# The down projection of a ternary feed-forward layer computed per pair of token tiles with Strassen's seven products

### Which function is being tuned?

```python
def reference(x, w_qkv, w_out, w_gate, w_up, w_down):
    x = layernorm(x + attention(x, w_qkv, w_out))     # 16 heads of 64, rotary, causal
    x = layernorm(x + ffn(x, w_gate, w_up, w_down))
    return x

def _weight_quant(w):
    scale = 1.0 / jnp.clip(jnp.mean(jnp.abs(w)), 1e-05)
    return jnp.clip(jnp.round(w * scale), -1.0, 1.0) / scale
def _act_quant(x):
    scale = 127.0 / jnp.clip(jnp.max(jnp.abs(x), axis=-1, keepdims=True), 1e-05)
    return jnp.clip(jnp.round(x * scale), -128.0, 127.0) / scale
def _bitlinear(x, w):
    return jnp.einsum('bsi,oi->bso', _act_quant(x), _weight_quant(w))
def ffn(x, w_gate, w_up, w_down):                     # 1024 -> 4096 -> 1024
    gate = silu(_bitlinear(x, w_gate))
    return _bitlinear(gate * _bitlinear(x, w_up), w_down)
```

### What was edited?

Two token tiles (2p, 2p+1) and the two halves of the inner and of the output dimension are seen as 2x2 blocks. Seven products, each of one 128 x 2048 left operand and one 2048 x 512 weight block (16 matmuls), take the place of the eight block products (128 matmuls) of a pair. The left operands are f16 integers: two are blocks as they come from the transposing DMA, five are sums or differences of two blocks that VectorE makes (mix). Of the seven weight operands two are ternary blocks and five are sums or differences that GpSimd makes, once, in fp8; all are stored to DRAM (d_td), and every product's 1 MB is loaded again for every pair, into one of three buffers (TS). The products go between the chunks of gate and up, and into three PSUM banks in turn; VectorE adds each into one or two quarters of the result (read: 12 per pair, where before there were 4). The last two pairs' products come after the last chunk. The work of quantizing x and h in tiles 5 and later takes the places that it had in tiles 1 to 4.

```diff
+    d_td = nc.dram_tensor("tds", [8, 128, 7 * 1024], FP8, kind="Internal").ap()
...
-        TD = at("TD", o_V, [128, 32, 1024], FP8)
...
+        TS = [at("TS", o_V + i * 8 * K, [128, 16, 512], FP8) for i in range(3)]
+        tdst = [at("tdst", o_V + i * 9 * K, [128, 9 * 1024], FP8) for i in range(2)]
+        hq = at("hq", o_V + 24 * K, [128, 8, 512], F16)
...
+        AQ = [[at("AQ", o + i * 4 * K, [128, 16, 128], F16) for i in range(n)] for o, n in ((o_E, 5), (o_xT, 7))]
+        AQ[0] += [at("AQ", o_tail + (16 + 4 * i) * K, [128, 16, 128], F16) for i in range(2)]
...
-        hqT = at("hqT", o_LR, [128, 32, 128], BF16)
...
+        SLOT_OF = (2, 3, 1, 0, 5, 6, 4)
+        A_OF = (0, 3, 4, 5, 1, 2, 6)
+        A_NEED = (1, 2, 5, 6, 7, 9, 8)
+
+        GOES = (((0, 1, 1), (1, 1, 1)), ((0, 0, 1), (1, 0, 1)), ((0, 0, 1), (1, 1, 1)), ((0, 0, -1), (0, 1, 1)),
+                ((0, 0, 1),), ((1, 0, 1), (1, 1, -1)), ((1, 1, 1),))
+        READS = [sum(len(g) for g in GOES[:k]) for k in range(8)]
+        S_BANKS = (AV[0], AV[1], SU)
...
+        def prods_after(t, n):
+
+            p = (t - LAGD) // 2
+            if t < LAGD or n % 2 == 0:
+                return []
+            if t == LAGD:
+                return {3: [(0, 0)], 5: [(0, 1)], 7: [(0, 2), (0, 3)]}.get(n, [])
+            if t % 2 == 0:
+                return [(p, n // 2)]
+            return [(p, 4 + n // 2)] if n < 7 else []
...
-            def down(t, dst, last):
-                order = [(kc, hf) for kc in range(32) for hf in range(2)]
-                if last:
-                    order = [(kc, hf) for hf in range(2) for kc in range(32)]
-                for kc, hf in order:
-                    if kc == 0:
-                        if t == 0:
-                            sy.wait_ge(s_ao, 32)
-                        elif t < NT - LAGD:
-                            sy.wait_ge(s_ev, 2 * (t - 1) + hf + 1)
-                        elif t == NT - LAGD:
-                            sy.wait_ge(s_sg, 8 * NT)
-                        else:
-                            sy.wait_ge(s_ev, 2 * (t - 2) + hf + 1)
-                    if kc % 8 == 0:
-                        sy.wait_ge(s_hT, 4 * t + kc // 8 + 1)
-                    if kc % 2 == 0:
-                        sy.wait_ge(s_td, kc // 2 + 1)
-                    ins = e.matmul(dst[hf], hqT[:, kc, :], TD[:, kc, hf * 512:(hf + 1) * 512],
-                                   start=(kc == 0), stop=(kc == 31))
-                    if kc % 8 == 7 and hf == 1:
-                        ins.then_inc(s_dn, 1)
-                    elif kc == 31:
-                        ins.then_inc(s_dh, 1)
-
-            for t in range(NT + LAGD):
-                td = t - LAGD
-                if t < NT:
-                    if t + 2 < NT:
-                        outproj(t + 2, 0, range(8))
-                    for n in range(8):
-                        gate_up(t, n)
-                        if n == 1 and t + 2 < NT:
-                            outproj(t + 2, 1, range(8))
-                    if td >= 0:
-                        down(td, AV, False)
+            def product(p, k):
+                y = 7 * p + k
+                sy.wait_ge(s_A, 9 * p + A_NEED[k])
+                sy.wait_ge(s_ts_in[y % 3], 16 * (y // 3 + 1))
+                if y < 2:
+                    sy.wait_ge(s_ao, 32)
+                elif y == 2:
+                    sy.wait_ge(s_ln, 32)
                 else:
-                    down(td, AV if (t - NT) % 2 else G, td == NT - 1)
+                    sy.wait_ge(s_wa, READS[7] * ((y - 3) // 7) + READS[(y - 3) % 7 + 1])
+                for kc in range(16):
+                    ins = e.matmul(S_BANKS[y % 3], AQ[p // 7][A_OF[k]][:, kc, :], TS[y % 3][:, kc, :],
+                                   start=(kc == 0), stop=(kc == 15))
+                ins.then_inc(s_prod, 1)
+
+            for t in range(NT):
+                if t + 2 < NT:
+                    outproj(t + 2, 0, range(8))
+                for n in range(8):
+                    gate_up(t, n)
+                    if n == 1 and t + 2 < NT:
+                        outproj(t + 2, 1, range(8))
+                    for p, k in prods_after(t, n):
+                        product(p, k)
+            for p in (NPAIR - 2, NPAIR - 1):
+                for k in range(7):
+                    product(p, k)
...
-            def hconv(t, g):
-                if t:
-                    sy.wait_ge(s_dn, 4 * (t - 1) + g + 1)
-                on(e.tensor_scalar(hqT[:, g * 8:(g + 1) * 8, :].rearrange("p a b -> p (a b)"),
-                                   hraw[:, g * 8:(g + 1) * 8, :].rearrange("p a b -> p (a b)"), -RND16, None,
-                                   ALU.add), s_hr[g], 16 * (t + 1)).then_inc(s_hT, 1)
...
+            def to_int(p, i):
+                A = flat(AQ[p // 7][i])
+                on(e.tensor_scalar(A, A, -RND16, None, ALU.add), s_hr[i + 4 * (p // 7)], 32 * (p % 7 + 1)).then_inc(s_A, 1)
+
+            def mix(p, k):
+
+                a, b, c, d, x5, x6, x7 = [flat(A) for A in AQ[p // 7]]
+                if k in (2, 3, 6) and p in range(1, 7):
+                    sy.wait_ge(s_prod, 7 * (p - 1) + k + 1)
+                if k == 2:
+                    ins = on(e.tensor_tensor(x5, a, d, ALU.add), s_A, 9 * p + 2)
+                elif k == 3:
+                    ins = on(e.tensor_tensor(x6, a, b, ALU.add), s_A, 9 * p + 3)
+                elif k == 4:
+                    ins = on(e.tensor_tensor(b, b, d, ALU.subtract), s_A, 9 * p + 6)
+                elif k == 6:
+                    ins = on(e.tensor_tensor(x7, c, a, ALU.subtract), s_A, 9 * p + 4)
+                else:
+                    ins = on(e.tensor_tensor(c, c, d, ALU.add), s_A, 9 * p + 8)
+                ins.then_inc(s_A, 1)
+
+            def read(p, k):
+
+                for i, (tok, hf, sign) in enumerate(GOES[k]):
+                    t = 2 * p + tok
+                    y = half(yr[p % 2][tok], hf)
+                    sy.wait_ge(s_yr[2 * (p % 2) + tok], 16 * (p // 2 + 1))
+                    b = before_read(k, (tok, hf))
+                    if b:
+                        sy.wait_ge(s_wa, READS[7] * p + b)
+                    on(e.scalar_tensor_tensor(y, S_BANKS[(7 * p + k) % 3], (dsc if sign > 0 else ndsc)[:, t:t + 1], y,
+                                              ALU.mult, ALU.add), s_prod, 7 * p + k + 1).then_inc(s_wa, 1)
+                for i, (tok, hf, sign) in enumerate(GOES[k]):
+                    if not any((tok, hf) == g[:2] for m in range(k + 1, 7) for g in GOES[m]):
+                        t = 2 * p + tok
+                        link(on(e.bn_stats(cols2(t, 6 * hf, 6), half(yr[p % 2][tok], hf)),
+                                s_wa, READS[7] * p + READS[k] + i + 1))
...
+            a, z = NPAIR - 2, NPAIR - 1
+            to_int(a, 1)
+            to_int(a, 2)
+            mix(a, 2)
+            mix(a, 3)
+            norm2(2 * a - 1)
+            read(a, 0)
+            mix(a, 4)
+            mix(a, 6)
+            read(a, 1)
+            mix(a, 5)
+            read(a, 2)
+            to_int(z, 0)
+            read(a, 3)
+            read(a, 4)
+            stats2(2 * a)
+            to_int(z, 3)
+            to_int(z, 1)
+            to_int(z, 2)
+            mix(z, 2)
+            read(a, 5)
+            norm2(2 * a)
+            mix(z, 3)
+            read(a, 6)
+            stats2(2 * a + 1)
+            mix(z, 4)
+            mix(z, 6)
+            read(z, 0)
+            mix(z, 5)
+            norm2(2 * a + 1)
+            for k in range(1, 5):
+                read(z, k)
+            stats2(2 * z)
+            norm2(2 * z)
+            read(z, 5)
+            read(z, 6)
+            stats2(2 * z + 1)
+            norm2(2 * z + 1)
...
+            for i in range(8):
+                B21, B22, X1, X3, X4, X6, X7, B11, B12 = [tdst[i % 2][:, s * 1024:(s + 1) * 1024] for s in range(9)]
+                sy.wait_ge(s_td, 2 * i + 2)
+                e.tensor_tensor(X1, B11, B22, ALU.add, saturate=False).then_inc(s_comb, 1)
+                e.tensor_tensor(X3, B12, B22, ALU.subtract, saturate=False).then_inc(s_comb, 1)
+                e.tensor_tensor(X4, B21, B11, ALU.subtract, saturate=False).then_inc(s_comb, 1)
+                e.tensor_tensor(X6, B11, B12, ALU.add, saturate=False).then_inc(s_comb, 1)
+                e.tensor_tensor(X7, B21, B22, ALU.add, saturate=False).then_inc(s_comb, 1)
...
+            def store_td(i):
+                sy.wait_ge(s_comb, 5 * i + 5)
+                e.dma_start(out=d_td[i], in_=tdst[i % 2][:, 1024:8 * 1024]).then_inc(s_tdst[i % 2], 16)
+
+            def load_ts(y):
+                for i in range(2):
+                    sy.wait_ge(s_tdst[i], 64)
+                if y >= 3:
+                    sy.wait_ge(s_prod, y - 2)
+                e.dma_start(out=TS[y % 3].rearrange("p (i b) c -> p i (b c)", i=8),
+                            in_=d_td.rearrange("i p (s c) -> p s i c", s=7)[:, SLOT_OF[y % 7]]
```

(197 more changed lines are left out.)

95 lines of the change are left out of this document (32 added, 63 removed).

### What does the profiler show before the change?

One profiled execution on the slowest core, in us unless ns is written; L12 is line 12 of the kernel. 1 busy time (PEld: TensorE's weight loads), 2 busy tenths in 40 slices (PEclk: granted clock), 3 DMA queues, 4 the chain that ended last, 5 costly groups with the idle time before them and its releaser, 6 DMA issues.

```text
span 1209.9 us, 22438 instructions; the slowest of 8 cores (1197.8 to 1209.9 us)
## 1 busy us (share of the span) xinstructions
PE 1121.9 (93%) x8816; PEld 512.9 (42%) x8838; DVE 703.7 (58%) x999; ACT 643.0 (53%) x815; POOL 116.4 (10%) x186
## 2 busy tenths in 40 slices
PE   3998878899889867999999999999999999999997
PEld 1443434444344433444444444444444444444443
DVE  2359786677677734587884544544544544543343
ACT  3337778898789988344444344344344344342400
POOL 3011243122231320000000000000000000000000
PEclk9999999999999999999999999999999999999999
DMA  9999989976999985657786344344343433342482
GB/s 278 319 322 331 295 267 305 324 240 204 313 302 321 289 272 148 178 149 219 216 195 153 79 122 114 88 113 113 96 118 101 96 95 98 71 104 70 99 166 75
DMA packets 152983, 225.56 MB, mean 186 GB/s; under 512 B 108144, under 2 KB 112368, under 8 KB 137520
## 3 DMA queue, kind: packets, MB, share of 16 engines
q1 hardware_dynamic: 149040, 214.28, 61.2%
q0 software_dynamic: 3840, 9.84, 2.9%
HBM read 148.19 MB, written 46.53 MB: 161 GB/s over the span
## 4 chain that ended last, share of the span: by engine, by line
PE 67%; ACT 13%; DMA 9%; DVE 3%; POOL 3%; issue 3%; SPq 1%; POOLq 0%; DVEq 0%; ACTq 0%
PE sc L775 33%; PE av L797 16%; ACT E L876 11%; PE pj L611 5%; PE pj L729 4%; PE av L704 3%; PE sc L657 3%; PE sc L797 2%; DMA ring<-wg 2%; DMA ring<-wqk 2%; POOL E L1232 2%; DMA ring<-wv 2%; PE su L704 1%; DMA ring<-wu 1%; POOL swp L1213 1%
## 5 line engine op out<-in xcount | busy, mean ns | idle before, releaser
L876 ACT ACTIVATE E<-sc,cst 128x1024 bf16<-128x1024 f32 (+1 forms) x288 | 289.8, 1067 | 37.5 <-PE sc L657 37.1
L899 ACT ACTIVATE sg<-sc,st 128x512 bf16<-128x512 f32 x128 | 87.8, 686 | 316.7 <-PE sc L775 315.7
L775 PE MATMUL sc<-TU,xqT 128*128 128x512 fp8e4 x1024 | 241.9, 379 | 1.1 <-DVE h L1121 1.0
L775 PE MATMUL sc<-TG,xqT 128*128 128x512 fp8e4 x1024 | 242.2, 379 | 0.2 <-ACT sg L899 0.2
L797 PE MATMUL av<-TD,hqT 128*128 128x512 fp8e4 x896 | 195.7, 379 | 0.0
L1121 DVE TENSOR_TENSOR h<-sc,sg 128x512 f32<-128x512 f32 x128 | 88.4, 691 | 159.1 <-PE sc L775 149.3
L611 PE MATMUL pj<-xT,wqk 128*64 128x512 bf16 (+1 forms) x928 | 132.1, 394 | 22.6 <-DVE xT L964 20.4
L775 PEld LDWEIGHTS sc<-TU,xqT 128*128 128x128 bf16 x1024 | 99.9, 98 | 122.6 <-issue 2.5
L775 PEld LDWEIGHTS sc<-TG,xqT 128*128 128x128 bf16 x1024 | 100.3, 98 | 121.7 <-issue 1.5
L797 PEld LDWEIGHTS av<-TD,hqT 128*128 128x128 bf16 x896 | 87.7, 98 | 105.7
L657 PE MATMUL sc<-QK,QK 64*128 64x512 bf16 (+3 forms) x640 | 99.5, 358 | 30.4 <-ACT E L876 26.9
(11 more groups left out here) (88 smaller groups left out, 867.0 us busy)
## 6 DMA issues: line engine op xcount, KB each, us to landing
ring<-wg SPq DMA_DIRECT2D x28, 1024.0 KB, 17.0
ring<-wu SPq DMA_DIRECT2D x28, 1024.0 KB, 10.9
ring<-wd SPq DMA_DIRECT2D x16, 1024.0 KB, 10.8
dstg<-wd SPq DMA_DIRECT2D x16, 1024.0 KB, 6.8
hqs<-hq SPq DMA_DIRECT2D x64, 256.0 KB, 3.1
ring<-wqk SPq DMA_DIRECT2D x8, 1024.0 KB, 13.3
ring<-xu SPq DMA_DIRECT2D x8, 1024.0 KB, 25.2
swp<-QK POOLq DMA_DIRECT2D x64, 128.0 KB, 8.7
```

The source lines that it names most:

```text
L775: ins = e.matmul(bank[n % 2], xqT[t % 2][:, kc, :], W[:, n, kc * 512:(kc + 1) * 512], start=(kc == 0), stop=(kc == 7))
L876: on(e.activation(E[s % NE][:, :, a:z], SC[s % 2][:, :, a:z], AF.Exp, bias=c_(4), scale=0.125), s_sc, s + 1).then_inc(s_exp, 1)
L899: on(e.activation(sg[n % 2], G[n % 2], AF.Silu, scale=col(t, 19)), s_g, i + 1).then_inc(s_sg, 1)
```

### What were the times without the change?

| | us |
|---|---|
| median of 3 runs | 1210.51 (1209.09 to 1215.67) |
| profiled execution: time | 1211.54 |
| profiled execution: span of the slowest core (core 0) | 1209.9 |
| spans of the 8 cores | 1197.8 to 1209.9 |
| TensorE busy (PE) | 1121.9 (93%), 8,816 matmuls |
| VectorE busy (DVE) | 703.7 (58%) |
| ScalarE busy (ACT) | 643.0 (53%) |
| GpSimd busy (POOL) | 116.4 (10%) |

### Did it help?

New time over old: 1.0601, so slower.

| | before | changed |
|---|---|---|
| median, us | 1209.8 (4 runs) | 1283.87 (4 runs, 1282.39 to 1287.25) |
| ratio, 95% interval | | 1.0601 (1.0575 to 1.0626) |
| profiled execution: span of the slowest core | 1209.9 | 1280.9 (core 5) |

The account below looks back on a forecast made before the run. The prediction took TensorE as the bound (busy 99.89 of a hundred us in the second phase): 1210.5 - 27.6 (matmuls saved) + 7 (start) + 12 (end) = 1202 us, range 1187 to 1227.

Parts of the forecast that it names:

- The saving: Down projection, second phase: 16 matmuls of 128 fewer per pair, 128 in all, 27.6 us, every one on the path.
- VectorE still fits: Per pair: eight more reads of 0.74 us and five sums, at most 20 us in 82 us, fit beside VectorE's existing half.
- the bound of 2.8: VectorE's sums of 2,048 columns: each at most four times the 0.69 us of a 512-column one.
- The streamed weights fit: Second phase: DMA queues were busy 0.42 of the time, so the weight loads still fit.
- Tile 4: After tile 3: five GpSimd sums, a store and a first load, about 25 us against 17 us of other work; 7 us lost.
- The end: After the last chunk: fourth product's weights issued at some 11.5 us, landing near 18, wanted at 10.4; priced at 12 us.
- strongest way to a slower kernel: Last two pairs: eleven 1 MB loads each cost 6.8 us where the product takes 3.45; 37 us, not 12; gives 1227 us.
- the rival: Last two pairs: eleven loads at full cost, 37 us, giving 1227 us; slower by over 0.5% had chance 0.24.

### Why was the prediction wrong?

The forecast was 1202 us, 1187 to 1227, faster; the changed kernel took 1283.87, slower by 6.0%. The main cause: the saved matmuls were real, 27.6 us, but where TensorE depends on newly made or freshly loaded weight operands with nothing to cover the delay, in the first five tiles and in the stretch after the last chunk of gate and up, it lost 89 us (21.1 in tiles 0 to 3, 30.7 in tile 4, 37.6 at the end). The prediction named two of the three places, priced them at 7 and 12 us, and put the third at nothing.

**The saving: right.** 128 matmuls fewer at 0.216 us are 27.6 us. In the middle of the phase it shows: a tile with 192 matmuls takes 41.4 us. TensorE's busy time fell by only 10 us (1121.9 to 1111.5, each on its run's slowest core), because after its longer waits TensorE ran at the lower of its two clocks: 77 matmuls of this phase on core 5 show 0.63 us in place of 0.38 (some 17 us in all, an estimate from twice the 0.216 us for each), and a product after such a wait took 5.3 to 6.3 us and not 3.45.

**"VectorE still fits": right in sum, wrong in timing.** The five sums of left operands took 1.21 us each, under the bound of 2.8, and VectorE is busy for 255 of 400 us between 700 and 1100 us. But TensorE waited for left operands that VectorE reached late: that is the 9.7 us lost in tiles 5 to 15, 6.0 of them in tile 14, for which the sum had no term.

**"The streamed weights fit": right in the middle, wrong at the end.** With 49 MB less to load (each weight load cut to an eighth of its bytes), tiles 5 to 15 did not change (474.1 to 473.9 us), and the end shortened by 16.1 us.

**Tiles 0 to 3: a term left out, 21.1 us.** The prediction looked at the last weight unit only and took the seven before it for free. Plain loads in place of the turns (the transposing DMAs of x and h) gave back 1.6 us. With a third staging buffer beside that, these tiles fell from 143.8 to 134.3 us: VectorE had waited for stores that SyncE issued up to 10 us after the sums were done and that took up to 13.4 us to land. With the sums on GpSimd left out as well they fell to 124.3, the time of before. The other half was thus GpSimd stretching VectorE's instructions, which took 127.8 us of these tiles beside the sums and 114.3 without: the scaling of y took 2.47 us beside the sums and 0.80 without. By the Trainium skill's page "SBUF — State Buffer", section "Who interferes with whom", the two engines share a port pair under an exclusive lock, taken among others by VectorE's single-source copies and scalings in their fast modes, and whoever comes second waits for the whole instruction. The rows agree: those forms stretch from 0.42 to 2.22 and from 0.80 to 2.47 us beside a 2.0 us sum, while the reductions stay at 0.69.

**Tile 4: priced at 7 us, measured 30.7.** The prediction added sums, a store and a load to 25 us after the end of tile 3, against 17 us of other work. The first product came 44.7 us after the first gate matmul of tile 4, where the 72 matmuls ahead of it take 15.5 (on the slowest core). The sums were faster than priced (10.5 us for five, not 13.5). What it left out is the queue: SyncE issued the last store 14 us after it could go, behind eight turns. Plain loads in the turns' place gave back 7.8 us, the store ahead of the loads of h and the first weight loads in the midst of them another 8.5, the sums left out 4.4. Some 10.6 us are left; in the trace of that last kernel TensorE is idle for 8.1 us of this tile, 6.6 of them for the landing of the first weights, and pays some 2.3 us at the lower clock. So even with the queue mended the store and the load, one after the other, are longer than the work beside them.

**The end: priced at 12 us, measured 37.6.** The mechanism was named (the fourth product's weights behind the last tile's quantizing), its size was not. They were issued 24.2 us after the last chunk, not 11.5, because eight turns of h, at 1.2 to 2.2 us of queue time each, and a wait of 4.7 us for a store of h to land stood ahead too; the product started 18.3 us later than TensorE could have taken it. Another 19.3 us went in the ten products after it, with weight loads behind an output store that had to land. From 87.3 us with plain loads for the turns, a better order of issue alone gave 79.4 us, an eighth of the bytes alone 71.2, and both, with the sums left out too, 62.2. The two costs add, and bytes are the larger: a load of 1 MB takes 8 us to land while a product takes 3.45, and each load that is issued late shows all of it. With the order mended it is no shorter: one took 15.35 us.

The prediction's strongest way to a slower kernel was eleven loads at their full 6.8 us, 37 us in all. The end came to that size, but by luck: half of it was lost before the fourth product could start, by late issue, and the ten products after it lost 1.9 us each and not 3.4. With its 1227 us the rival still missed by 57, for want of the loss in the first five tiles.

With the order mended, the sums left out and an eighth of the bytes the kernel was level with the one before (ratio 1.0006, 0.9987 to 1.0026). Tile 4, tiles 5 to 15 and the end still lose 10.6, 9.6 and 7.5 us there, in sum 27.7 us, as much as the algorithm saves. So even with most of the cost of making and moving the operands taken away, the saving was spent on waits.

### What carries over to other kernels?

When TensorE has no gap, a saving of 2% of its work is easily lost to the first uncovered chain of make, store and load (30.7 us in one tile here). Price such a chain at each end of the stage where nothing runs beside it, with the queue that issues it read entry by entry, in program order, at each entry's own issue time and its waits. A stream that fits as a mean rate must also fit where its consumer runs back to back: with three buffers a landing of 8 us and a use of 3.45 make one product every 3.8 us (an estimate, a third of their sum), which would cost only 0.4 us each; a load that its queue issues late costs the whole 8. And an idle engine next to a busy VectorE is not free: look at which of VectorE's instructions get longer beside GpSimd.

### What did the runs show of the hardware that was not expected?

- Beside a 2.0 us fp8 addition on GpSimd, VectorE's scaling of 1,024 f32 columns took 2.47 us and not 0.80, and its f16 to bf16 conversion 2.22 and not 0.42.
- A load of 1 MB in 1,024 pieces of 1 KB lands only 1.1 us later than one in 8 KB rows (median 8.9 and 7.8 us). But with the 1 KB pieces in flight, issuing a 256 KB load of h held SyncE for up to 7.9 us on some core; with long rows it held it for 2.9 at most.
- A turning DMA of h held SyncE's queue for 2.6 us in the median in the changed kernel (1.2 to 7.2, all cores) and for 1.2 in the kernel before (1.2 to 4.7). A plain load of the same bytes in its place held it for 0.5 us (0.3 to 5.8): less, but beside the streamed weights it too could be held for long.
